# The second FFN product by Strassen's scheme on a kernel of eight cores

## What was changed

```diff
+NPAIR = NTB // 2
+NQ = 4
+NU = NPAIR * NQ
+SLOT = [4, 5, 1, 6, 7, 0, 8]
+BLOCKS = [(0, 0), (1, 1), (0, 1), (1, 0)]
...
+    def w2_block(j):
+        n, r = divmod(j, 4)
+        dq = n // 16 * 2 + (1 if r in (1, 3) else 0)
+        fc = (32 if r in (1, 2) else 0) + n % 16 * 2
+        return w2_h[dq, :, fc * 512:fc * 512 + 1024]
+    def b_piece(n, r):
+        if r == 1 and n < 16:
+            return wf[1][:, n * 1024:(n + 1) * 1024]
+        return bs[n % 2][r]
+    def forms_stored(e, n, pieces=range(4)):
+        for r in pieces:
+            k = (n + 1, 2 * max(n - 15, 0), 2 * max(n - 15, 0), 2 * (n + 1))[r]
+            if k:
+                e.wait_ge(s_bst[r], 16 * k)
     def sp_v2(e, j):
         if j >= 3:
             e.wait_ge(s_v2s, j - 2)
-        e.dma_start(out=gp[j % 3],
-                    in_=w2_h[j // 32, :, (j % 32) * W2S:(j % 32 + 1) * W2S]
-                    ).then_inc(s_v2l[j % 3], 16)
...
+    def sp_forms_store(e, j):
+        n, r = divmod(j, 4)
+        p, jj = divmod(n, 16)
+        todo = [[(4, b_piece(n, 0))], [(1, b_piece(n, 1)), (0, fo[0])],
+                [(2, fo[1]), (3, fo[2])], [(6, fo[3]), (5, fo[4])]][r]
+        if p == 0 and r in (1, 2):
+            return
+        if r == 0:
+            e.wait_ge(s_v2s, j + 1)
+        else:
+            e.wait_ge(s_bf, 5 * n + (0, 1, 3, 5)[r])
+        for pos, src in todo:
+            e.dma_start(out=wf_h[7 * p + pos, :, jj * 1024:(jj + 1) * 1024],
+                        in_=src).then_inc(s_bst[r], 16)
+    def sp_g_piece(e, g):
+        u, b = divmod(g, 4)
+        tile = 2 * (u // NQ) + BLOCKS[b][0]
+        piece = u % NQ + 4 * BLOCKS[b][1]
+        i = (2 * piece + 1) * NTB + tile
+        e.wait_ge(s_gs[i % 4], 16 * (i // 4 + 1))
+        i -= NTB
+        e.wait_ge(s_gs[i % 4], 16 * (i // 4 + 1))
         if g == 0:
             e.wait_ge(s_v2s, NW2)
         if g >= 3:
             e.wait_ge(s_xq2, g - 2)
         e.dma_start(out=gp[g % 3],
-                    in_=g_h[tile, :, k * 1024:(k + 1) * 1024]).then_inc(s_gl[g % 3], 16)
+                    in_=g_h[tile, :, piece * 1024:(piece + 1) * 1024]).then_inc(s_gl[g % 3], 16)
+    def sp_at_store(e, g):
+        u, b = divmod(g, 4)
+        e.wait_ge(s_x2e, g + 1)
+        e.dma_start(out=at_h[g, :, :], in_=av[u % 2][b]).then_inc(s_ats[u % 2], 16)
+    def sp_at_loads(e, u):
+        e.wait_ge(s_m2, 7 * (u - 1))
+        if u == NU:
+            e.wait_ge(s_ats[0], 64 * NU // 2)
+            e.wait_ge(s_ats[1], 64 * NU // 2)
+        for b in range(4):
+            e.dma_start(out=av[u % 2][b], in_=at_h[4 * (u - NU) + b, :, :]
+                        ).then_inc(s_al[u % 2], 16)
+    def sp_form(e, pos, q):
+        e.wait_ge(s_m2, 7 * (NU - NQ + q) + pos + 1)
+        if q >= 2:
+            e.wait_ge(s_wf[pos][q % 2], 16)
+        e.dma_start(out=wf[pos][:, q * 4096:(q + 1) * 4096],
+                    in_=wf_h[7 + pos, :, q * 4096:(q + 1) * 4096]
+                    ).then_inc(s_wf[pos][q % 2], 16)
...
+                if i >= 4 and v2_at(i - 4) is not None:
+                    sp_forms_store(e, v2_at(i - 4))
                 if tb == 0 and 1 <= fs < NFS - 1:
                     e.wait_ge(s_hb, fs * NTB)
                     sp_b1(e, fs + 1)
-                if fs == NFS - 1 and 2 <= tb < 10:
-                    sp_g_piece(e, 0, tb - 2)
-                if fs == NFS - 1 and tb == 9:
-                    w2_stored(e)
-                    e.wait_ge(s_m1, NG1 - NTB + 8)
-                    e.dma_start(out=w2s[2], in_=wq2_h[2, :, :]).then_inc(s_w2l[2], 16)
-        e.wait_ge(s_m1, NG1)
-        e.dma_start(out=w2s[3], in_=wq2_h[3, :, :]).then_inc(s_w2l[3], 16)
-        e.wait_ge(s_fin, 2)
-        e.dma_start(out=b2b, in_=b2_h[:].partition_broadcast(128)).then_inc(s_b2, 16)
-        for tile in range(1, NTB):
-            for k in range(8):
-                sp_g_piece(e, tile, k)
+                if fs == NFS - 1 and tb in (2, 3, 4, 7):
+                    sp_g_piece(e, min(tb - 2, 3))
+                if fs == NFS - 1 and tb in (6, 9, 13):
+                    f = (6, 9, 13).index(tb)
+                    forms_stored(e, NW2 // 4 - 1)
+                    e.wait_ge(s_m1, NG1 - NTB + 4 * (f + 1))
+                    e.dma_start(out=wf[4 + f], in_=wf_h[4 + f, :, :]).then_inc(s_wl2[f], 16)
+        for g in range(4, 4 * NU):
+            sp_g_piece(e, g)
+            if g == 12:
+                e.wait_ge(s_fin, 2)
+                e.dma_start(out=b2b, in_=b2_h[:].partition_broadcast(128)).then_inc(s_b2, 16)
+            sp_at_store(e, g - 4)
+            if g % 16 == 11 and g > 16:
+                sp_y0_store(e, g // 16 - 1)
+            if g == 4 * NU - 1:
+                for pos in range(7):
+                    sp_form(e, pos, 0)
+        for g in range(4 * NU - 4, 4 * NU):
+            sp_at_store(e, g)
+        for q in (1, 2):
+            for pos in range(7):
+                sp_form(e, pos, q)
+        sp_at_loads(e, NU)
+        for pos in range(7):
+            sp_form(e, pos, 3)
+        sp_at_loads(e, NU + 1)
+        for u in range(NU + 2, 2 * NU):
+            sp_at_loads(e, u)
+            if u == NU + 2:
+                sp_y0_store(e, NPAIR - 1)
...
+        if n >= 2:
+            e.wait_ge(s_bf, 5 * (n - 1))
+            forms_stored(e, n - 2, (0, 1))
         e.wait_ge(s_v2r, j + 1)
-        e.activation(out=dst, in_=gp[j % 3], func=AF.Sign, bias=magn[:, 0:1],
+        e.activation(out=b_piece(n, r), in_=gp[j % 3], func=AF.Sign, bias=magn[:, 0:1],
                      saturate=False).then_inc(s_v2s, 1)
-    def act_t2(e, tile, k):
-        g = tile * 8 + k
-        if k == 0 and tile == 0:
+    def act_t2(e, g):
+        u, b = divmod(g, 4)
+        if g == 0:
             e.wait_ge(s_m1, (NFS - 1) * NTB)
-        if k == 0 and tile == 1:
+        if g == 4:
+            e.wait_ge(s_m1, NG1)
+        if b == 0 and u >= 2:
+            e.wait_ge(s_m2, 7 * (u - 1))
+            e.wait_ge(s_ats[u % 2], 64 * (u // 2))
+        e.wait_ge(s_t2, g + 1)
+        e.activation(out=av[u % 2][b], in_=tbank[1], func=AF.Copy).then_inc(s_x2e, 1)
+    def act_copy(e, v, i):
+        pos, dst = [(0, 0), (1, 1), (2, 2), (5, 3)][i]
+        e.wait_ge(s_m2, 7 * (NQ * v + 3) + pos + 1)
+        if i == 0 and v == 0:
+            for g in range(4):
+                e.wait_ge(s_gs[g], 16 * NG1 // 4)
             e.wait_ge(s_gx, NG1)
-            for i in range(4):
-                e.wait_ge(s_gs[i], 16 * NG1 // 4)
-        if k == 0 and tile >= 2:
-            e.wait_ge(s_m2, (tile - 1) * NDQ)
-        e.wait_ge(s_t2, g + 1)
-        e.activation(out=xq2t[tile % 2][:, k * 1024:(k + 1) * 1024], in_=tbank[g % 2],
-                     func=AF.Copy).then_inc(s_x2e, 1)
+        if i == 0 and v >= 1:
+            e.wait_ge(s_y, 4 * v)
+        e.activation(out=ct[dst], in_=ps[pos], func=AF.Copy).then_inc(s_ca, 1)
...
+        for g in range(4, 8):
+            act_t2(e, g)
+        rstd_of(e, kr + 1, 2, NTB - 2, epsc)
+        for g in range(8, 4 * NU):
+            u, b = divmod(g, 4)
+            if u % NQ == 0 and b < 2:
+                act_copy(e, u // NQ - 1, b)
+            if u % NQ == 0 and b == 2:
+                act_copy(e, u // NQ - 1, 2)
+            act_t2(e, g)
+            if u % NQ == 0 and b == 3:
+                act_copy(e, u // NQ - 1, 3)
...
-        def quantise2(tile, k):
-            g = tile * 8 + k
-            if g == 0:
-                w2_stored(e)
+        def quantise2(g):
+            u, b = divmod(g, 4)
+            tile = 2 * (u // NQ) + BLOCKS[b][0]
             e.wait_ge(s_gl[g % 3], 16 * (g // 3 + 1))
             put(e.tensor_scalar(out=gp[g % 3], in0=gp[g % 3], scalar1=mn2[:, tile:tile + 1],
                                 scalar2=qa2[:, tile:tile + 1], op0=ALU.subtract, op1=ALU.mult))
+            if g == 0:
+                forms_stored(e, NW2 // 4 - 1)
+                e.wait_ge(s_bf, 5 * NW2 // 4)
             if g >= 2:
                 e.wait_ge(s_t2, g - 1)
             e.tensor_scalar(out=xq2[g % 2], in0=gp[g % 3], scalar1=MAGIC, scalar2=-MAGIC,
                             op0=ALU.add, op1=ALU.add).then_inc(s_xq2, 1)
+        def sum_of(u, which):
+            a = av[u % 2]
+            blocks_ready(e, u, 2 if which == 0 else 4)
+            if which == 0:
+                e.tensor_add(a[4], a[0], a[1]).then_inc(s_sd, 1)
+            else:
+                e.tensor_add(a[7], a[3], a[1]).then_inc(s_sd, 1)
...
+        def combine(v, step):
+            pos, src, dst, op = [(3, 2, 4, ALU.add), (4, 2, 5, ALU.add),
+                                 (4, 0, 2, ALU.subtract), (6, 3, 0, ALU.add)][step]
+            e.wait_ge(s_ca, 4 * v + (3, 3, 3, 4)[step])
+            e.wait_ge(s_m2, 7 * (NQ * v + 3) + pos + 1)
+            if step == 2:
+                e.wait_ge(s_cb, 4 * v + 2)
+            if step == 3:
+                e.wait_ge(s_cb, 4 * v + 3)
+                e.wait_ge(s_pc, 4 * v + 1)
```

(202 more changed lines are left out.)

217 lines of the change are left out of this document (84 added, 133 removed).

## The computation

```python
x = L0_attn_x                                  # (8, 2048, 2048) f32
x = x + _layernorm(_L0_attn_ref(_layernorm(x), A_log, D, W_xproj))   # a selective scan, 16 states
x = x + _layernorm(_L0_ffn_ref(_layernorm(x), w1, b1, w2, b2))

def _activation_quant(x):
    scale = 127.0 / jnp.clip(jnp.max(jnp.abs(x), axis=-1, keepdims=True), EPS_ACT)
    return jnp.clip(jnp.round(x * scale), -128, 127) / scale
def _weight_quant(w):
    scale = jnp.clip(jnp.mean(jnp.abs(w)), EPS_W)
    return jnp.clip(jnp.round(w / scale), -1, 1) * scale
def _bitlinear(x, w, b):
    xq = _activation_quant(_layer_norm(x)); wq = _weight_quant(w)
    return jnp.einsum('bsd,fd->bsf', xq, wq) + b
def _L0_ffn_ref(x, w1, b1, w2, b2):
    h = _bitlinear(x, w1, b1)                  # 2048 -> 8192
    h = jax.nn.gelu(h, approximate=False)
    return _bitlinear(h, w2, b2)               # 8192 -> 2048
```

## Where the time went without the edit

| | |
|---|---|
| time, median of 3 runs | 3957.93 us (3956.81 to 4286.47) |
| time of the profiled execution | 3951.94 us, its span 3950.4 us |
| spans of the 8 cores | 3931.6 to 3950.4 us, granted clock 0.953 to 0.959 |
| busy over the span | PE 88%, DVE 73%, ACT 59%, POOL 48% |

### Its profile

How to read it: one execution, slowest core, us unless ns; L and a number is a source line. 1 busy time by engine, 2 the same in 40 slices (tenths; PEclk the granted TensorE clock), 3 DMA queues, 4 the chain that set the end, 5 groups by cost and what they waited for, 6 DMA issues and landing times.

```text
span 3950.4 us, 61164 instructions; the slowest of 8 cores (3931.6 to 3950.4 us)
## 1 busy us (share of the span) xinstructions
PE 3458.9 (88%) x18692; PEld 2304.7 (58%) x18692; DVE 2882.4 (73%) x3289; ACT 2326.5 (59%) x4188; POOL 1914.3 (48%) x1543
## 2 busy tenths in 40 slices
PE   6887887878878688887869999999999999999998
PEld 5776777767767577776754444444444444444443
DVE  4989999999998899999987777777774333333332
ACT  5877878778788787877856777777431111111110
POOL 5978888888887788888851222222200000000000
PEclk9898999999999899899989999999999999999999
DMA  6776464464644636446354788988555333233331
GB/s 209 245 218 199 150 220 154 169 205 150 225 149 139 225 137 215 158 163 228 141 202 159 258 259 258 286 285 281 184 176 175 101 98 115 86 118 107 96 107 38
DMA packets 167620, 700.02 MB, mean 177 GB/s; under 512 B 18816, under 2 KB 27648, under 8 KB 122752
## 3 DMA queue, kind: packets, MB, share of 16 engines
q1 hardware_dynamic: 146000, 603.56, 46.2%
q0 software_dynamic: 20912, 92.28, 7.1%
q10 hardware_dynamic: 384, 0.26, 0.0%
HBM read 577.28 MB, written 118.75 MB: 176 GB/s over the span
## 4 chain that ended last, share of the span: by engine, by line
PE 52%; DVE 25%; issue 11%; ACT 7%; DMA 3%; DVEq 1%; POOL 0%; ACTq 0%; SPq 0%; POOLq 0%
PE pb L1525 21%; PE pb L1548 20%; DVE pb L1077 11%; DVE hcb L1093 6%; PE pb L1440 4%; ACT pb L700 3%; PE pb L1456 3%; DMA r_s<-tok 2%; DVE hcb L1077 2%; PE pb L1414 1%; PE pb L1503 1%; DVE bnst L986 1%; DVE res L1264 1%; DMA cbf<-bc_s 1%; ACT wsl L620 1%
## 5 line engine op out<-in xcount | busy, mean ns | idle before, releaser
L1303 POOL TENSOR_TENSOR ub<-dxt,bbf 128x1024 f32<-128x1024 f32 x512 | 1214.8, 2384 | 60.5 <-DMA bbf<-bc_s 41.9
L1440 PE MATMUL pb<-xlt,wxt 128*128 128x256 f32 x4096 | 942.8, 385 | 77.2 <-DVE dtb L1061 75.9
L700 ACT ACTIVATE pb<-dtb,appT 128x255 f32<-128x255 f32 x2048 | 847.1, 461 | 206.6 <-DVE pb L1077 102.8
L1077 DVE TENSOR_TENSOR_SCAN pb<-pb,ub 128x1024 f32<-128x1024 f32 x384 | 880.1, 2292 | 92.6 <-ACT pb L700 64.8
L1548 PE MATMUL pb<-w2s,xq2t 128*128 128x512 fp8e4 x4096 | 908.2, 380 | 0.0
L1525 PE MATMUL pb<-w1s,xq1t 128*128 128x512 fp8e4 x4096 | 888.4, 380 | 9.3 <-DVE hb L1209 9.3
L1440 PEld LDWEIGHTS pb<-xlt,wxt 128*128 128x128 f32 x4096 | 768.0, 192 | 194.2 <-issue 96.8
L1456 PE MATMUL pb<-identT,hcb 128*128 128x128 f32 x4096 | 586.1, 307 | 335.0 <-DVE hcb L1093 333.5
L1456 PEld LDWEIGHTS pb<-identT,hcb 128*128 128x128 f32 x4096 | 546.2, 161 | 378.2 <-issue 376.5
L1525 PEld LDWEIGHTS pb<-w1s,xq1t 128*128 128x128 bf16 x4096 | 400.7, 98 | 492.2 <-issue 13.3
L1548 PEld LDWEIGHTS pb<-w2s,xq2t 128*128 128x128 bf16 x4096 | 397.0, 98 | 458.2 <-issue 5.7
(11 more groups left out here) (112 smaller groups left out, 2893.3 us busy)
## 6 DMA issues: line engine op xcount, KB each, us to landing
wxt<-wxpt SPq DMA_DIRECT2D x128, 1024.0 KB, 8.9
wsl<-w1t SPq DMA_DIRECT2D x72, 1024.0 KB, 7.4
wsl<-w2t SPq DMA_DIRECT2D x64, 1024.0 KB, 6.5
gp<-w2t SPq DMA_DIRECT2D x128, 512.0 KB, 5.2
g_s<-gb SPq DMA_DIRECT2D x256, 256.0 KB, 3.5
gp<-g_s SPq DMA_DIRECT2D x128, 512.0 KB, 4.7
w1r<-w1t POOLq DMA_DIRECT2D x112, 512.0 KB, 5.9
tok<-x SPq DMA_DIRECT2D x32, 1024.0 KB, 10.5
```

What stands on the lines that cost most here:

```text
L700: e.activation(out=a_ps[g % 2][:, n * TC + 1:(n + 1) * TC], in_=dtb[k % 3][:, 1:TC], func=AF.Exp, scale=app[:, dh * NST + s:dh * NST + s + ...
L1077: e.tensor_tensor_scan(out=out, data0=a_ps[g % 2], data1=ub[:, u:u + 4 * TC], initial=0.0, op0=ALU.mult, op1=ALU.add).then_inc(s_sc, 1)
L1303: e.tensor_mul(ub[:, at_:at_ + 4 * TC].rearrange("p (n t) -> p n t", n=4), dxt[k % 2].unsqueeze(1).to_broadcast([128, 4, TC]), bbf[:, j * ...
L1440: mm = e.matmul(x_ps, wxt[k % 2][:, dc * 128:(dc + 1) * 128], xlt[c % 2][:, dc * TC:(dc + 1) * TC], start=(dc == 0), stop=(dc == ND - 1))
```

## Expected

TensorE was taken to bound the second FFN product. 3958 - 111 (matmuls) - 28 (old waits) + 25 + 15 (pass one) + 13 (start) + 15 (reload) + 5 (end) + 10 (first product) = 3902 us, range 3860 to 3965 us.

## Measured

Run time went up by 5.1%.

The kernel became slower. It took 4148.04 us and 4166.58 us, against 3954.9 to 3957.93 us before: 1.051 times as long, with an interval of 1.048 to 1.055.

What follows compares the result with a forecast made beforehand.

Steps and rivals of the forecast that it cites:

- Fewer matmuls: Second FFN product: 3584 of 4096 matmuls stay, so 512 x 0.216 = 111 us less, all on the path.
- The start of the second product: Second unit's first block loads only after the last GELU, transposes behind the first product, moments of 14 tiles: 13 us.
- The end: More steps after the last matmul: 5 us more.
- The first product: TensorE always busy there; 160 GpSimd passes and 12 MB more stores add about 10 us.
- VectorE fits: Pass one: VectorE quantises four blocks of 0.80 + 0.69 us within each 14 us unit, so it keeps pace.
- the last combination of a pair: Pass one: with GpSimd's 2.4 us two-operand passes it delays the following unit 1 to 4 us, eight times: 15 us.
- the unit with the endings: Pass one, every fourth unit: 5.8 us of endings and statistics; TensorE waits about 3.6 us next unit, seven times: 25 us.
- the reload: Between the passes, 14 MB of weight forms and the stored activations are reloaded: 15 us.
- The way named as the strongest to a slower kernel: GpSimd's weight forms and added stores lag, SyncE waits, first product stretches some 150 us: 4050 us; slower by over 2% 0.07.

## Looking back

### Why the prediction was wrong

The main cause of the measured outcome: GpSimd's additions of bf16 blocks (2.1 us each, three in each of 64 units) hold VectorE still wherever VectorE has two operands in SBUF, or does the first step of the quantisation, and VectorE feeds TensorE. This hold-up is called the lock below. TensorE's waits for VectorE in the second product were 28 us before and 252 us after. With the additions moved to VectorE they were 99 us, and the same computation took 3954 to 3973 us where the changed kernel took 4148 and 4167 us; with passes of the same kind put back on GpSimd, on a tile that nobody reads, it took 4226 and 4244 us (the kernel before took 3991 and 3998 us beside it). A VectorE sum that takes 0.69 us alone took 2.15 us in the mean in the changed kernel. The Trainium skill, "SBUF — State Buffer", section "Who interferes with whom", has this as a rule: VectorE and GpSimd share a pair of ports as an exclusive lock, and a VectorE instruction with two SBUF inputs contends with a GpSimd instruction that reads SBUF. The traces agree: the sum with two operands in SBUF and the bias pass with two were held up to 2.60 us, while the statistics pass (0.694 us) and the combination with one operand in PSUM (0.684 us) kept their length beside a busy GpSimd. The quantisation passes, with one operand of full size, were held too: the first up to 2.60 us for 0.81, the second to 1.50 us for 0.69 where it met a GpSimd sum of P.

Point by point, for a forecast of 3902 us (3860 to 3965 us) and a measured 4148 us. (Pass one and pass two are the two halves of the output columns; a unit is one pair of token tiles by a quarter of the half depth, 64 units in all; sums of A add activation blocks, sums of P combine the seven products.)

- Fewer matmuls, 512 x 0.216 = 111 us less: right. In the kernel with all sums on VectorE 168 matmuls in a row passed in 36.42 us, still 0.217 us each. With the transposes that stand in the stretch the work fell by 109 us.
- The start of the second product, 13 us: right. TensorE waited 8.7, 3.0 and 1.0 us there. The end, 5 us more: measured 7 us. The first product, 10 us: right on the slowest core, where it took 10 us longer; over the eight cores it was 4 to 28 us. GpSimd made the weight forms there in passes of 2.0 us and was about 0.7 busy, and VectorE was not held up: its bias pass (one operand in PSUM) took 0.750 us, 0.751 before, and its statistics and its minimum and maximum passes kept their 0.67 to 0.68 us.
- Pass one, "VectorE fits": this is the step that failed. The sum added up VectorE's durations as they were with GpSimd idle (0.80 us for the first step of the quantisation, 0.75 us for the bias pass). It had no term for GpSimd's three sums of A, and counted GpSimd's slowness only for the last combination of a pair. VectorE's passes became 1.11 and 1.20 us in the mean, the sum that waits for a unit's last block 2.53 us. So an ordinary unit, forecast without a wait, waits 2.3 us; the unit with the endings (the bias and statistics passes of the pair) before it was forecast at 3.6 us and waits about 8.2 us; the unit behind a pair's last combination was put at 1 to 4 us and waits 5.7 us. With the additions moved to VectorE these three were none, 5.0 and 2.2 us, so the endings' term was also some 1.4 us low by itself. Forecast for pass one and the start together: 53 us of waits. Measured: 144 us.
- Pass two had no term of its own but 15 us for the reload. Measured: 108 us of waits for sums; 23 us of them stand between the passes, and 9 to 15 us in nearly every pair. There VectorE does the bias passes, the layer norm and four output pieces of a pair before it makes the next unit's sums. With the outputs one unit later and the lock as it was, the wait in a pair was 3 to 5 us, and the second product 32 to 58 us shorter, core by core. With GpSimd's additions left out and the order as it was, the waits for sums were 42 us in both passes. Each of the two takes away most of these waits: the queue is too long because its passes are held up.
- TensorE's clock was left out of the sum. Where it waits 2 us or more, the granted clock often falls to its lower level (1.2 GHz): eight matmuls then span 3.0 to 3.6 us where they span 1.89 us at 2.4 GHz. The granted clock was 0.89 in 3300 to 3500 us, 0.99 before. With small gaps this is 66 us; how much of it is the clock alone was not separated.
- The way named as the strongest to a slower kernel, weight forms and stores that hold up the first product by some 150 us, happened only in small. On the slowest core TensorE waited 12 us for rounded weights of the first product, where it had not before; ScalarE, which rounds them, had waited 66 us for GpSimd.

The terms on the slowest core: 9 us before the second product, -109 us of work, +224 us of waits, +66 us of clock and gaps, +7 us at the end, 197 us together. The forecast had the waits at +40 us (68 us of new ones less the 28 us of the kernel before) and no term for the clock: 184 and 66 us of the miss are these two.

The saving did not show either once GpSimd's sums of A were gone. With all sums on VectorE the second product took 955 us for 973 us before: 99 us of waits and 26 us of rest, where there were 28 and 6, stand against 109 us of work saved. The 18 us that remain are used up by a later start of the second product (14 us) and a longer end (6 us), slowest core against slowest core. Moving the endings as well gave 3 to 9 us more in the second product and no measurable gain in the time (0.996 to 1.002 of before). GpSimd's four sums of P for each pair still held VectorE up a little there (its second quantisation pass took 1.49 us beside one of them, for 0.69). Which part of the last waits comes from that, which from the order in which blocks are loaded and which from VectorE's own length was not separated.

### What to carry to other kernels

Before work is given to an idle GpSimd, look at what VectorE does in the same stretch: passes with two SBUF operands, and quantisation steps in f32 from SBUF, stood still here while a GpSimd pass ran, so where they meet one they are to be priced at 2.4 to 2.6 us and not at their own 0.7 to 0.8 us. The passes with an operand in PSUM and the statistics did not. A scheme that trades TensorE work for additions is worth what it saves only while its additions, their order in VectorE's queue and the clock after each short wait are all in the sum. When two causes act on one queue, remove the larger first: here GpSimd's sums of A were worth 190 us, and the order of the queue was worth some 48 us of the second product with them and under 10 us without.

### What the runs showed of the hardware that was not expected

- The hold-up is mutual: VectorE's 0.69 us became 2.60 us behind a GpSimd pass that had begun 0.06 us earlier, and GpSimd's next 2.12 us became 2.56 us, in alternation.
- No tile need be shared. On a tile that no other engine touches, GpSimd's passes held up VectorE's sums just the same (2.38 us each).
- Five passes on VectorE took little more of its time than two beside three on the idle engine: 3.6 us a unit against 3.2 us (229 us for 315 sums, 168 us for 106).
- A wait of 2.3 us can be enough to lower TensorE's clock for the next eight matmuls (3.0 us for 1.89), and in other units the same wait left it at full clock; after waits of 10 us and more it was low each time that was looked at (3.6 us for eight matmuls behind a wait of 10.5 us).
